# Cross-attention kernel: the rows of negated maxima sent by ScalarE in two transfers instead of by the sync queue in eight

### What does this kernel compute?

```python
mu = jnp.mean(x, -1, keepdims=True)
var = jnp.var(x, -1, keepdims=True)
xn = (x - mu) * rsqrt(var + 1e-5) * gamma + beta
Q, K, V = split_heads(xn @ Wq.T), split_heads(ctx), split_heads(ctx)   # 32 heads of 32
scores = einsum('bhsd,bhtd->bhst', Q, K) * 32 ** -0.5
probs = softmax(where(mask, scores, -inf), axis=-1)
attn = einsum('bhst,bhtd->bhsd', probs, V)
return x + merge_heads(attn) @ Wout.T
```

### Which lines change?

The eight transfers of one step (four heads, a high and a low row each, issued by the sync engine after `bt_lo`) become two, one for the high rows of all four heads and one for the low rows. ScalarE issues them. In a step they stand in the last slot between its two pairs of exponentials (in step 0 behind the last one). The four semaphores `bias_in[h]` become one, and TensorE waits for it once, ahead of the first score of head 0.

```diff
@@ -246,7 +246,7 @@
     stack_in = [sem(f"stack_in{h}") for h in range(HPG)]
     m_ready, mx_freed, bt_ready, bt_hi, bt_lo = (
         sem("m_ready"), sem("mx_freed"), sem("bt_ready"), sem("bt_hi"), sem("bt_lo"))
-    bias_in = [sem(f"bias_in{h}") for h in range(HPG)]
+    bias_in = sem("bias_in")
     sums_turned, recip_ready = sem("sums_turned"), sem("recip_ready")
     scores_ready, exp_done, tile_used, pool_used = sem("scores_ready"), sem("exp_done"), sem("tile_used"), sem("pool_used")
     gate = sem("gate")
@@ -321,14 +321,6 @@
                 for h in range(HPG):
                     key_rows(u % RING, h)
                     query_rows(u % RING, h)
-
-            def bias_rows(n, u):
-
-                r = u % RING
-                sp.wait_ge(bt_lo, n + 1)
-                for h in range(HPG):
-                    sp.dma_start(QS[r][BIAS:BIAS + 1, h, :].bitcast(F32), BTh[h:h + 1, :].bitcast(F32)).then_inc(bias_in[h], 16)
-                    sp.dma_start(QS[r][BIAS + 1:ROWS, h, :].bitcast(F32), BTl[h:h + 1, :].bitcast(F32)).then_inc(bias_in[h], 16)
 
             def fixed_rows():
 
@@ -368,8 +360,6 @@
             with sp.Fori(1, GROUPS // 2 - 1) as i:
                 for g in range(2):
                     next_wq(g, 2 * i + g)
-            bias_rows(0, 0)
-
             sp.wait_ge(q_done, BATCH * GROUPS - 1)
             keys_split(1)
             for h in range(2):
@@ -386,9 +376,8 @@
                 later_rows(r)
             load_values(3, 1, 1)
             stack(2, 2)
-            bias_rows(1, 1)
-
-            def step(n, u, g, values, stacks, bias):
+
+            def step(n, u, g, values, stacks):
 
                 if values:
 
@@ -397,18 +386,16 @@
                 if stacks:
 
                     stack(n + 2, u + 2)
-                if bias:
-                    bias_rows(n + 1, u + 1)
 
             with sp.Fori(0, LOOPS) as j:
                 for u in range(1, RING + 1):
-                    step(RING * j + u, u, 2 * j + (u + 3) // BATCH, True, True, True)
+                    step(RING * j + u, u, 2 * j + (u + 3) // BATCH, True, True)
             for n in APART:
                 if n == STEPS - 2:
                     for g in range(2):
                         sp.wait_ge(pv_done, n - 1 + g)
                         sp.dma_start(WR[g], wo_v[:, g, :]).then_inc(wo_in[g], 16)
-                step(n, n % RING, (n + 3) // BATCH, n + 3 < STEPS, n + 2 < STEPS, n + 1 < STEPS)
+                step(n, n % RING, (n + 3) // BATCH, n + 3 < STEPS, n + 2 < STEPS)
             with sp.Fori(0, WOUT_BLOCKS // 2 - 1) as i:
                 for g in range(2):
                     sp.wait_ge(wo_ready, 2 * i + g + 1)
@@ -548,9 +535,15 @@
             def bias_high(n, par):
                 act.wait_ge(bt_ready, n + 1)
                 if not is_first(n):
-                    for h in range(HPG):
-                        act.wait_ge(bias_in[h], 32 * n)
+                    act.wait_ge(bias_in, 32 * n)
                 nc.scalar.activation(BTh[:, :], MX[par][0:HPG, 0:S], ACT.Copy).then_inc(bt_hi, 1)
+
+            def bias_rows(n, u):
+
+                r = u % RING
+                act.wait_ge(bt_lo, n + 1)
+                act.dma_start(QS[r][BIAS:BIAS + 1, :, :].bitcast(F32), BTh[:, :].bitcast(F32)).then_inc(bias_in, 16)
+                act.dma_start(QS[r][BIAS + 1:ROWS, :, :].bitcast(F32), BTl[:, :].bitcast(F32)).then_inc(bias_in, 16)
 
             act.sem_inc(q_copied, 2)
             act.wait_ge(rows_in[0], FIRST_ROWS)
@@ -577,6 +570,7 @@
                     act.wait_ge(q_done, BATCH * g)
                     nc.scalar.activation(warm[:, :], cols[:, 0:1], ACT.Exp)
                     key_high(1, BUFFER["keys", 1])
+                    bias_rows(0, 0)
                 for b in range(BATCH):
                     q_copy(BATCH * g + b, BATCH * g + b)
 
@@ -614,8 +608,12 @@
                     if tt == 0 and not first:
                         pv_copy(n - 1)
                     at = high_and_bias(n, items[tt][0], at)
+                    if tt == TT - 1 and not first and bias(1)[0] in flat(items):
+                        bias_rows(n + 1, u + 1)
                     exps(n, u, tt, 1)
                     at = high_and_bias(n, items[tt][1], at)
+                if first:
+                    bias_rows(n + 1, u + 1)
 
             step(0, 0, FIRST_STEP, FIRST_PARITY, first=True)
             with act.Fori(0, LOOPS) as j:
@@ -897,8 +895,8 @@
 
             def scores(n, u, tt, h):
                 q = TT * HPG * n + HPG * tt + h
-                if tt == 0:
-                    pe.wait_ge(bias_in[h], 32 * (n + 1))
+                if tt == 0 and h == 0:
+                    pe.wait_ge(bias_in, 32 * (n + 1))
                 pe.wait_ge(exp_done, q + 1)
                 nc.tensor.matmul(SX[h % 2][:, :], KS[u % RING][0:ROWS, h, tt * P:(tt + 1) * P], QS[u % RING][0:ROWS, h, :],
                                  start=True, stop=True).then_inc(scores_ready, 1)
```

### Where does the old version spend its time?

One profiled execution on the slowest core, in us unless ns is written; L12 is line 12 of the kernel. 1 busy time (PEld: TensorE's weight loads), 2 busy tenths in 40 slices (PEclk: granted clock), 3 DMA queues, 4 the chain that ended last, 5 costly groups with the idle time before them and its releaser, 6 DMA issues.

```text
span 779.7 us, 11211 instructions
## 1 busy us (share of the span) xinstructions
PE 711.5 (91%) x3585; PEld 405.7 (52%) x3585; DVE 484.1 (62%) x496; ACT 354.3 (45%) x613; POOL 391.3 (50%) x106
## 2 busy tenths in 40 slices
PE   2599999668999999999999999999999999889998
PEld 2478788433444444444444444444444444468886
DVE  6743442058577677877778787787777765742321
ACT  4631112234565566565665566556565656500000
POOL 1000000227477596866968669686696867910000
PEclk9599999779899899999999999999999999989999
DMA  9521100415425243252442523425243212213331
GB/s 339 135 57 55 55 0 1 115 44 122 115 63 122 54 97 95 68 137 52 97 109 48 141 56 95 105 68 124 54 96 73 64 42 83 82 54 108 108 108 54
DMA packets 45407, 68.12 MB, mean 87 GB/s; under 512 B 11300, under 2 KB 27814, under 8 KB 45358
## 3 DMA queue, kind: packets, MB, share of 16 engines
q1 hardware_dynamic: 45332, 67.65, 32.2%
q10 hardware_dynamic: 36, 0.01, 0.0%
HBM read 25.18 MB, written 4.19 MB: 38 GB/s over the span
## 4 chain that ended last, share of the span: by engine, by line
PE 78%; SPq 6%; DVE 6%; DMA 4%; issue 3%; ACT 2%; ACTq 0%; DVEq 0%
PE SX L903 16%; PE MX L883 15%; PE PV L919 14%; PE MX L1047 12%; PE SM L909 6%; PE PV L854 6%; PE SM L854 6%; DMA R<-BTl 3%; SPq L330 3%; SPq L331 2%; PE MX L831 2%; DVE mx L711 1%; DVE BTl L717 1%; ACT BTh L553 1%; PE MX L825 1%
## 5 line engine op out<-in xcount | busy, mean ns | idle before, releaser
L711 DVE TENSOR_REDUCE mx<-MX 128x1 f32<-128x1024 f32 x256 | 302.6, 1217 | 143.0 <-PE MX L883 142.7
L594 ACT ACTIVATE PR<-SX 128x512 f32<-128x512 f32 x512 | 279.7, 594 | 199.4 <-PE SX L903 199.1
L474 POOL TENSOR_TENSOR acc<-acc,PR 128x2048 f32<-128x2048 f32 x64 | 293.2, 4581 | 36.1 <-ACT PR L594 29.7
L903 PE MATMUL SX<-R 99*128 99x512 f32 x512 | 189.0, 442 | 16.1 <-DMA R<-BTl 8.1
L474 POOL TENSOR_TENSOR acc<-PR 128x2048 f32<-128x2048 f32 x16 | 73.3, 4579 | 256.5 <-ACT PR L594 148.0
L883 PE MATMUL MX<-R 97*128 97x512 f32 x512 | 164.6, 418 | 19.7 <-issue 10.2
L903 PEld LDWEIGHTS SX<-R 99*128 99x128 f32 x512 | 91.6, 192 | 137.3 <-ACT PR L594 83.0
L883 PEld LDWEIGHTS MX<-R 97*128 97x128 f32 x512 | 89.4, 190 | 107.3 <-DVE mx L711 65.6
L919 PE MATMUL PV<-PR,C 128*32 128x512 f32 x1024 | 143.2, 633 | 0.1
L1047 PE MATMUL MX<-R 128*128 128x512 f32 x192 | 47.1, 406 | 5.6 <-DVE R L790 5.6
L799 DVE TENSOR_TENSOR PR<-PR,MX 128x512 f32<-128x512 f32 x16 | 11.0, 687 | 58.6 <-PE MX L1047 57.1
(11 more groups left out here) (75 smaller groups left out, 528.7 us busy)
## 6 DMA issues: line engine op xcount, KB each, us to landing
R<-KTh SPq DMA_DIRECT2D x128, 128.0 KB, 2.3
PR<-in_x SPq DMA_DIRECT2D x16, 512.0 KB, 4.2
C<-in_ctx SPq DMA_DIRECT2D x16, 512.0 KB, 3.5
R<-KTl SPq DMA_DIRECT2D x64, 128.0 KB, 2.3
R<-QTh SPq DMA_DIRECT2D x128, 64.0 KB, 2.0
acc<-in_L_xattn_Wq SPq DMA_DIRECT2D x8, 512.0 KB, 3.4
R<-QTl SPq DMA_DIRECT2D x64, 64.0 KB, 2.0
C<-in_L_xattn_Wout SPq DMA_DIRECT2D x8, 512.0 KB, 3.3
```

Of the source, the lines that this page charges most:

```text
L474: nc.gpsimd.tensor_tensor(acc[:, :, :], a, PR[:, tt % RING, :, :], ALU.add).then_inc(pool_used, 1)
L594: nc.scalar.activation(PR[:, tt % RING, h, :], SX[h % 2][:, :], ACT.Exp, scale=SCALE).then_inc(exp_done, 1)
L711: nc.vector.tensor_reduce(mx[:, u % 2, c:c + 1], MX[par][:, :], mybir.AxisListType.X, ALU.max, negate=True).then_inc(mx_freed, 1)
L903: nc.tensor.matmul(SX[h % 2][:, :], KS[u % RING][0:ROWS, h, tt * P:(tt + 1) * P], QS[u % RING][0:ROWS, h, :], start=True, stop=True).then_ ...
```

### How fast was the old version?

| | before |
|---|---|
| median of three runs | 800.48 us |
| profiled execution: its own time, its span | 781.8 us, 779.7 us |
| mean granted TensorE clock | 0.952 |
| TensorE busy | 711.5 us, 91% |
| VectorE, ScalarE, GpSimd busy | 484.1, 354.3, 391.3 us |

### What did the forecast say?

TensorE was taken to bound the attention steps, starving at each boundary. 15 x 1.3 + 10 x 0.7 = 26 us, less 0.3 us per boundary, gave 21 us: from 800 to 779 us, range 764 to 795.

### What happened to the run time?

The kernel now needs 3.3% less time.

The change makes the kernel faster: the ratio to the kernel before is 0.967, 95% interval 0.962 to 0.971. The medians of ten runs each are 759.66 us (758.22 to 766.44) and 799.79 us (783.02 to 805.35). The medians differ by 40.1 us, 5.0%, more than the ratio says, because the kernel before spreads over 22 us and the ratio takes of each kernel only the runs within 1.5% of its fastest, four of ten before (median 785.7 us) and all ten after. What spreads the kernel before was not traced. The two traces, of executions of 757.0 and 781.8 us, differ by 24.8 us in their spans, 754.9 against 779.7 us.

The account below looks back on a forecast made before the run.

Parts of the forecast that it names:

- The eight issues one behind the other starve TensorE at each step boundary: Step boundary: sync queue begins eight row transfers from 388.55 to 392.91; scores wait, key transposes start at 395.07, forecast 1.3 us earlier.
- ScalarE can take the issues since it idles there: Step boundary: two issues of about 0.6 us each delay ScalarE's next exponentials about 0.6 us; it already idles 0.67 us.
- 1.3 us at each boundary at full clock, 2.0 at a low one: Gain per step boundary: key transposes 1.3 us earlier; 2.0 us where the clock falls after the starved stretch.
- 0.3 us taken off at each boundary for a later first score: Deduction at each of 15 boundaries, since one transfer now writes 8 KB into a single partition.
- Two thirds of the boundaries at the low clock: Of 15 step boundaries some two thirds run at the low clock, adding 10 x 0.7 us to the gain.
- The strongest counter: At boundaries, issues hold ScalarE over 1 us each, landing comes a microsecond later, all heads wait: 805 us; slower given 0.05.

### Why was the prediction right, and where its sum was off?

It forecast faster, by 21 us, 2.6%. Measured is 3.3%, 2.9 to 3.8%; the mechanism was right and the gain undersized. The main cause is that eight transfers one behind the other became two: the last issue moved from 5.06 us after VectorE's split to 1.34, and a step from 32.1 or 32.8 us to 30.3. The forecast's absolute range, 764 to 795 us, does not hold the median of 759.66 us. The kernel before ran from 783 to 805 us, and the forecast counted down from a median of 800.48 at the upper end of that, while the 3.3% are counted from 785.7. By the medians of all runs the gain is 5.0%, nearly twice the forecast, and that part of it stays unexplained.

- *The eight issues one behind the other starve TensorE at each step boundary.* Right, and the main cause. Merged into two but left on the sync engine, they gave ratio 0.969, against 0.967 for the change. In the trace of the change the start of the key transposes moved from 7.22 us after the split to 5.54. Two transfers on ScalarE whose last issue comes 1.23 us later gave only 0.994.
- *ScalarE can take the issues since it idles there.* Right, and no source of gain. Two issues delay its next exponentials by 0.34 us against the sync engine as issuer, which nothing waits for. All eight on ScalarE held it for 4.93 us and made the kernel 6% slower. The Trainium skill, page DMA: Bandwidth & Descriptors, section "Issuing engines are not separate DMA queues", says that initiating DMAs on several engines saves only the sequencer's time to initiate them, which is usually small beside the DMA. The runs agree with the first part: the engine made no difference (0.969 and 0.967). They do not bear out the second: the last of eight issues came 4.36 us behind the first, and one landed in 1.72 us.
- *1.3 us at each boundary at full clock, 2.0 at a low one.* This is the term that was most too small: steps shrank by 1.8 (32.1 to 30.3) and 2.5 us (32.8 to 30.3), both 0.5 us more, which over 15 boundaries is 7.5 us. The key transposes alone came 1.68 us earlier. The forecast had them start 2.7 us behind the first score; they start 2.22 us behind it when nothing interrupts the matmuls between.
- *0.3 us taken off at each boundary for a later first score.* Too much, by some 4 us in all: the first score starts 3.32 us after the split, 3.27 before. From issue to landing the 8 KB took 1.86 us (with the two issues behind ScalarE's last exponentials, where TensorE waits for exactly that), a single row of 2 KB 1.72. So the larger transfer costs only 0.14 us more. The effect that the term stood for is there, but small: with four transfers, whose first rows land earlier, the key transposes start 0.13 us earlier than with the change. (Worked out, 15 x 1.3 + 10 x 0.7 less 15 x 0.3 is 22 us, where the forecast wrote 21.)
- *Two thirds of the boundaries at the low clock.* It was 7 of 15, and at one of them, behind step 0, the clock is as low after the change. 8 x 1.8 + 7 x 2.5 = 31.9 us comes near the traces' 31.8 us (29.5 between the splits and 2.3 behind the last), but only in the sum: single steps shrank by 0.5 to 4.6 us.
- *Not foreseen: a stall of 8.4 us.* Once in the traced execution of the changed kernel TensorE waits 3.08 and 2.06 us, the first time behind a branch that closes its loop and takes 3.44 us, and then works at the low clock; the step takes 38.7 us. That hides a quarter of the gain of these two traces (33.2 becomes 24.8 us). The steps of the other traces show the like: one of 38.9 with two transfers on the sync engine, one of 39.0 with four, one of 39.9 with eight on ScalarE, one of 39.4 with the two issues behind ScalarE's last exponentials. The one trace of the kernel before has none with a long branch. Whether other executions of it do was not traced and stays open.
- *The strongest counter: over 1 us per issue and a microsecond more to land, 805 us.* Neither came: an issue took 0.59 us, and the landing 0.14 us more. But head 0 does wait for the transfer now, as this counter had it, by about 0.1 us.

### What carries over to other kernels?

When a consumer waits for several small transfers, find the last one. It lands at the start of the first issue, plus what one issue takes on its queue for each issue behind the first, plus the time from issue to landing (here 0.71 + 7 x 0.63 + 1.72 = 6.8 us after the split). Merge until that meets the moment when the consumer can start for other reasons. Beyond it there is nothing to gain: four transfers were worth as much as two, and with two the first consumer already waits for rows that only the later ones need. On a compute engine, put an issue where the engine would idle, and not behind work that delays it: the same two issues one pair of exponentials later gave back most of the gain.

### What did the runs show of the hardware?

A short starvation costs more than its idle time. In the kernel before, TensorE idled at a boundary some 0.5 and then 0.75 us and worked in pieces. At 7 of 15 boundaries the granted clock was low (at the one behind step 0 in both kernels, so not for this reason), at one of them to 0.62 on average over three microseconds, between the levels of 1.2 and 2.4 GHz, and the value matmuls took 1.94 us instead of 1.06. A step with the low clock at its boundary took 32.8 us, one without 32.1. With that second gap gone and the first at 0.39 us, the clock stayed at 1.00 at 13 of 15. Which gaps tip it was not taken apart, and their length alone does not tell: before the change, gaps of 0.74 and 0.73 us stand at the boundaries at 388 and 420 us, with a clock of 1.00 and 0.83. The kernel with the two issues behind ScalarE's last exponentials, with 1.07 us of waiting for its rows, kept the full clock at one boundary (1.00 over the ten microseconds from 391, step 31.5 us) and lost it at the next two (0.83 and 0.84 from 422 and 455, steps 33.2 and 33.7 us).

A transfer of four rows into one partition moved as fewer packets and landed nearly as soon as one of a single row: 1.86 us against 1.72 for four times the bytes. The sync queue carried 4096 packets less after the change (45332 to 41236), 32 for each of the 128 transfers of one row; ScalarE's queue carried 256 more (36 to 292), 8 for each of the 32 merged ones. That the 0.14 us come from this was not tested.

The stall of 8.4 us stands in the changed kernel at the boundary behind step 8, where one pass of TensorE's loop over steps ends and the next begins. The passes end behind steps 4, 8 and 12, and behind 12 the loop is left. The branch at the end took 0.24 us behind step 4, 3.44 behind step 8 and 0.08 behind step 12. The long steps of the other kernels go with a long branch too: 3.64 us with two transfers on the sync engine and 3.83 with eight on ScalarE, both behind step 8; 3.82 with four on the sync engine and 3.46 with the two issues behind ScalarE's last exponentials, both behind step 4. In each trace the other branch back took 0.24 or 0.25 us, and in that of the kernel before both took 0.21 to 0.24. Instruction transfers are the main traffic in the stall (4 of 5 packets from 438 to 447 us), and over the whole execution one instruction queue, q8, moved 26 packets in each of the five traces with a long branch and 17 in the one without. That TensorE waited for its instructions at the branch back is the likely reading, argued and not tested; why it falls on one pass and not on another, and what the second wait of 2.06 us is, stays open. The Trainium skill, page Runtime: NRT & Kernel Launch, section "Instruction fetch mechanics", says that a taken branch to a target outside what is loaded forces a fetch before execution goes on. The long branch and the traffic agree, but no run here took the loop away.
